# One halving instead of three in the general loop of a nucleus selection

## The chip, the cores and the metric

One core of one Trainium2 chip runs the whole program in one launch. The metric is device time in microseconds of one execution; the median of three runs stands for a kernel.

## The reference, cut to what matters

A graph layer and a mixture-of-experts layer follow each other on x of 3327 rows and 256 columns. Only the selection inside the graph layer is touched. Cut to that:

```
for n in range(2):                               # two steps, s = 0 and s = 1 below
    q = Xa @ W1.T @ W2.T ; k = Xa @ W3.T         # 64 columns
    probs = softmax(q @ k.T)                     # 3327 x 3327
    keep  = the largest probabilities of a row, in order, while the sum before them is < 0.9
    A     = probs * keep, each row divided by its sum
    Xf = R @ Xf ; Xa = A @ Xa                    # R: the given adjacency plus 1, rows normalised
    Z += Xf @ U1[n].T + Xa @ U2[n].T
h = layernorm(X + Z)                             # then x + h, and 8 experts, top 2, with GELU
```

What has to be found for each row is the value of the last kept probability, its level: the largest value v for which the values of at least v sum to 90% of the row.

## The kernel before

Rows go in 26 blocks of 128, one block a round, rows on partitions and the 3327 keys along the free dimension (3328 with one column of padding). A block's logits come from TensorE, ScalarE copies them to L (L558) and makes exponentials E from them (L589, the largest value of a row becomes 16), VectorE finds the level of each row, and `keep` (L854 and L857 in step 0, L857 alone in step 1, where ScalarE did the other half at L612) sets what lies under the level to zero. TensorE then transposes E (L453) and multiplies it with Xa (L465). Beside this it multiplies the adjacency (L497), which keeps it busy while VectorE works. Semaphores and the fixed order of each engine's program set what runs when; there is no planner. TensorE's program has the transposes of block k+1 behind the work of block k, so a late `keep` stops it at L453.

The level is found in three ways.

In step 0 `select` (L754) takes the 40 largest values of a row out of 128 candidates (the 8 largest of each of 16 column groups, L680) and looks in `window` (L694) where their running sum passes the target TT, 90% of the total (L704, L705). If that is not reached before c(3), the value down to which the list is complete, the row is open.

In step 1 the rows are flatter. GpSimd and ScalarE first bisect the bracket [lo, hi] of the level two times with probes (L384 to L398, L592 to L607), VectorE adds a third (`last_probe`, L889), and GpSimd's `aim` (L400) puts a threshold tF into the remaining bracket, so that the level lies some 19 values under it (AIM = 0.4 * 48). `candidates` (L687) sums everything under tF and takes the 8 largest of each group, and `window` looks at the 48 largest.

`any_row` (L732) reduces the flags of the 128 rows to one integer, and `search` (L786) is a loop on the chip: `while` that integer, read with L742, is not zero, it goes round (L790). Nothing is done when all rows are closed. A round has these parts:

- `digest` (L707) takes what the last window said: it closes rows, and moves the ends of the bracket of the open ones. hi becomes the lowest value that the window had seen, with the mass down to it; or lo becomes tF, if tF was already below the level.
- The halvings (L796 to L802), HALVINGS = 3 of them in a row. L797 and L798 take the mean of the bit patterns of hi and lo, L800 sums all values of at least that threshold over the 3328 columns, and `bracket` (L744) moves one end to it.
- L804 to L818 interpolate in the bracket by mass, with the same 19 values of room; where less than that is missing, or the bracket is narrow, the threshold is hi itself.
- `candidates`, `window`, `digest` again, then `any_row` (L823, L824), and `level` (L830) for all rows.
- In step 1 VectorE makes the block's M again with the new level (L827).

The halvings are done for all 128 rows, since the engine works on all partitions at once. GpSimd's and ScalarE's halvings in step 1 use the same constant HALVINGS and are written out apart.

VectorE's order in a round of step 0 is `rows_f` (L859), `largest`, `select`, `sums` (L883, L887), `search`, `keep`, `rows_a` (L874). In step 1 it is `rows_f`, `largest` of block k+3, `select` of block k+1, `sums`, `last_probe` of block k+2, `search`, `keep`, `rows_a`. Behind the graph layer come the second layer norm, the routing and 59 blocks of expert work, each stage behind a barrier of all engines.

Of the kernel before, what the change touches and what calls it, by code (L numbers as in the profile page):

```python
# [6 lines left out]
I32 = mybir.dt.int32  # L7
ALU = mybir.AluOpType
# [19 lines left out]
HALVINGS = 3  # L28
# [43 lines left out]
def build(nc, a, out):  # L72
    ctx = ExitStack()
    with ctx:
        gnn = ctx.enter_context(ExitStack())

        def sb(name, shape, dt=F32):
            return gnn.enter_context(nc.sbuf_tensor(name, shape, dt))
# [142 lines left out]
        M = sb("M", [P, NP])  # L221
# [44 lines left out]
        def e_of(s, i):  # L266

            if s == 0 or i % 4 < 2:
                return E[:, i % 2, :]
            return QK[:, :] if i % 4 == 2 else x0_flat[:, 0:NP]  # L270
# [10 lines left out]
        with nc.Block() as block:  # L281
# [377 lines left out]
            def _(dve):  # L659
                n = [0]  # L660

                def link(ins):
                    n[0] += 1
                    ins.then_inc(ch, 1)
                    dve.wait_ge(ch, n[0])

                def fresh():
                    dve.sem_clear(ch)
                    n[0] = 0

                c = lambda k: sm[:, k:k + 1]
# [15 lines left out]
                def candidates(e, p):  # L687

                    link(dve.scalar_tensor_tensor(M[:, :], e, tF[:, p, 0:1], e, ALU.is_lt, ALU.mult, accum_out=c(6)))
                    for t in range(NP // CW):  # L690
                        last = dve.max(CE[:, p, t * G8:(t + 1) * G8], M[:, t * CW:(t + 1) * CW])  # L691
                    link(last)

                def window(p, W, TT, Fh):  # L694

                    C, v = CE[:, p, :], lev[:, p, 0:1]
                    dve.tensor_reduce(c(1), C[:, G8 - 1:NC8:G8], AX.X, ALU.max)
                    for r in range(W // G8):
                        link(dve.max(U[:, r * G8:(r + 1) * G8], C))
                        if r < W // G8 - 1:  # L700
                            link(dve.match_replace(C, U[:, r * G8:(r + 1) * G8], C, 0.0))
                    dve.tensor_tensor(c(3), U[:, W - 1:W], c(1), ALU.max)
                    link(dve.tensor_tensor_scan(cum[:, 0:W], ones[:, 0:W], U[:, 0:W], Fh, ALU.mult, ALU.add))
                    link(dve.scalar_tensor_tensor(wv[:, 0, 0:W], cum[:, 0:W], TT, U[:, 0:W], ALU.is_ge, ALU.mult))  # L704
                    link(dve.tensor_reduce(v, wv[:, 0, 0:W], AX.X, ALU.max))  # L705
# [26 lines left out]
                def any_row():  # L732

                    link(dve.transpose(flT[:, :], fl[:, :]))
                    link(dve.tensor_reduce(fr[:, :], flT[:, :], AX.X, ALU.max))
                    for q in range(4):
                        last = dve.tensor_copy(fg[0:1, q:q + 1], fr[32 * q:32 * q + 1, :])
                    link(last)
                    link(dve.tensor_reduce(open_i[:, :], fg[:, :], AX.X, ALU.max))
# [4 lines left out]
                def bracket(p, TT):  # L744

                    t = tF[:, p, :]
                    dve.tensor_tensor(gei[:, 0:1], t[:, 1:2], TT, ALU.is_lt)
                    dve.tensor_tensor(gei[:, 1:2], t[:, 1:2], TT, ALU.is_lt)
                    dve.tensor_tensor(geo[:, 0:1], t[:, 1:2], TT, ALU.is_ge)
                    link(dve.tensor_tensor(geo[:, 1:2], t[:, 1:2], TT, ALU.is_ge))  # L750
                    dve.copy_predicated(hiF[:, p, :], gei[:, :], t)
                    link(dve.copy_predicated(loF[:, p, :], geo[:, :], t))
# [33 lines left out]
                def search(s, i):  # L786

                    p, e, total, TT = i % 2, e_of(s, i), S[:, i % 4:i % 4 + 1], c(0)
                    W, Fh, t, hi, lo = WIN if s else WIN0, tF[:, p, 1:2], tF[:, p, :], hiF[:, p, :], loF[:, p, :]
                    with dve.While(still):  # L790
                        fresh()
                        if s == 1:
                            dve.wait_ge(m_ok, i + 1)
                        link(dve.tensor_scalar(TT, total, TOP_P, None, ALU.mult))
                        digest(p, W, TT, Fh)
                        for _ in range(HALVINGS):  # L796
                            link(dve.tensor_scalar(c(6), hi[:, 0:1].bitcast(I32), 0.5, None, ALU.mult))  # L797
                            link(dve.scalar_tensor_tensor(t[:, 0:1].bitcast(I32), lo[:, 0:1].bitcast(I32), 0.5,  # L798
                                                          c(6), ALU.mult, ALU.add))
                            link(dve.scalar_tensor_tensor(M[:, :], e, t[:, 0:1], e,  # L800
                                                          ALU.is_ge, ALU.mult, accum_out=t[:, 1:2]))
                            bracket(p, TT)  # L802

                        link(dve.scalar_tensor_tensor(c(6), hi[:, 0:1], -AIM, TT, ALU.mult, ALU.add))  # L804
                        dve.tensor_tensor(c(7), lo[:, 1:2], hi[:, 1:2], ALU.subtract)
                        link(dve.tensor_tensor(c(6), c(6), hi[:, 1:2], ALU.subtract))
                        link(dve.tensor_scalar(c(7), c(7), 1e-9, None, ALU.max))
                        link(dve.reciprocal(c(7), c(7)))
                        link(dve.tensor_tensor(c(6), c(6), c(7), ALU.mult))
                        link(dve.tensor_scalar(c(6), c(6), 0.0, 0.98, ALU.max, ALU.min))  # L810
                        link(dve.tensor_copy(c(8), hi[:, 0:1].bitcast(I32)))
                        link(dve.scalar_tensor_tensor(c(7), lo[:, 0:1].bitcast(I32), 1.0, c(8), ALU.mult, ALU.subtract))
                        dve.tensor_tensor(c(9), c(6), c(7), ALU.mult)

                        link(dve.tensor_scalar(c(7), c(7), -512.0, None, ALU.is_ge))
                        link(dve.scalar_tensor_tensor(geo[:, 0:1], c(6), 0.0, c(7), ALU.is_le, ALU.max))
                        link(dve.tensor_tensor(t[:, 0:1].bitcast(I32), c(8), c(9), ALU.add))
                        link(dve.copy_predicated(t[:, 0:1], geo[:, 0:1], hi[:, 0:1]))  # L818
                        candidates(e, p)
                        link(dve.tensor_tensor(Fh, total, c(6), ALU.subtract))  # L820
                        window(p, W, TT, Fh)
                        digest(p, W, TT, Fh)
                        link(dve.tensor_scalar(fl[:, 0:1], st[:, p, 3:4], 0.0, None, ALU.is_gt))  # L823
                        any_row()  # L824
                        level(s, i)
                        if s == 1:
                            link(dve.tensor_scalar(M[:, 0:N], e[:, 0:N], lev[:, p, 0:1], STEEP, ALU.subtract, ALU.mult))  # L827
                    fresh()

                def level(s, i):  # L830

                    p, TT, v, Fg, Fe = i % 2, c(0), st[:, i % 2, 0:1], st[:, i % 2, 1:2], st[:, i % 2, 2:3]
                    dve.tensor_tensor(c(2), Fe, Fg, ALU.subtract)
                    dve.tensor_tensor(c(3), TT, Fg, ALU.subtract)
                    link(dve.reciprocal(c(1), v))
                    link(dve.tensor_scalar(sm[:, 2:4], sm[:, 2:4], c(1), None, ALU.mult))
                    dve.tensor_scalar(c(10), c(2), MAGIC, -MAGIC, ALU.add, ALU.add)
                    link(dve.tensor_scalar(c(4), c(3), MAGIC, -MAGIC, ALU.add, ALU.add))
                    dve.tensor_scalar(c(10), c(10), 1.0, None, ALU.max)
                    link(dve.tensor_tensor(c(5), c(3), c(4), ALU.is_gt))  # L840
                    link(dve.tensor_tensor(c(4), c(4), c(5), ALU.add))
                    link(dve.scalar_tensor_tensor(c(4), c(4), 1.0, c(10), ALU.max, ALU.min))
                    dve.reciprocal(c(6), c(10))
                    link(dve.scalar_tensor_tensor(c(8), c(4), v, Fg, ALU.mult, ALU.add))
                    dve.tensor_scalar(lev[:, p, 1:2], c(4), v, c(6), ALU.mult, ALU.mult)
                    dve.tensor_copy(lev[:, p, 0:1], v)
                    link(dve.scalar_tensor_tensor(c(8), S[:, i % 4:i % 4 + 1], 1e-12, c(8), ALU.mult, ALU.max))
                    link(dve.reciprocal(sinv[:, p:p + 1], c(8)))
# [556 lines left out]
```

## Time and profile before

| | us |
|---|---|
| median of 3 runs | 2503.54 |
| lowest and highest | 2500.76, 2503.81 |
| the profiled execution | 2504.8 |
| its span in the profile | 2502.8 |
| PE busy | 2015.0 |
| DVE busy | 1567.8 |
| ACT busy | 1106.6 |
| POOL busy | 813.6 |

In the profile PE is TensorE, DVE VectorE, ACT ScalarE, POOL GpSimd. Step 0 of the graph layer takes up to about 940 us of the span, step 1 up to about 2050 us, the rest is the second layer. A busy share is a mean over stages; which engine holds the others up is to be seen in the idle time of each and what ended it.

### The profile page before, as it was taken

The numbers are of one execution on the slowest core, as the hardware profiler recorded it, in microseconds if no ns is written. First come the engines' busy times: TensorE is split into PE (matmuls) and PEld (weight loads), VectorE is DVE, ScalarE is ACT, GpSimd is POOL, SyncE is SP. The second block draws the span as 40 slices with busy tenths as digits, with TensorE's granted clock in tenths as the row PEclk, the third lists the DMA queues.
The fourth block names the chain that finished last, engine by engine and source line by source line (L and its number), as shares of the span: only waits on it lengthen the run. The fifth ranks groups of instructions, "written<-read, shape, count | busy, mean of one in ns | idle before, by whom it ended". The sixth has DMA issues, their size and how long they took to land. (4 is left out here: it accounts for less than half of the span.)

```text
span 2502.8 us, 33050 instructions
## 1 busy us (share of the span) xinstructions
PE 2015.0 (81%) x10174; PEld 1607.9 (64%) x10174; DVE 1567.8 (63%) x4792; ACT 1106.6 (44%) x1670; POOL 813.6 (33%) x2288
## 2 busy tenths in 40 slices
PE   5899994999999998689999999999971430407998
PEld 4677773777777786476677667766751320407997
DVE  3656568555566551587788778877889839502332
ACT  4333331333333323767767776777671100103443
POOL 0000000000000000467666766676674100072443
PEclk9999996999999999899999999999985765558999
DMA  3111110111111112112111211111100026036886
GB/s 103 56 60 60 60 47 22 51 60 60 60 60 60 60 60 73 55 44 64 60 55 46 64 60 55 46 64 58 43 7 3 9 64 214 13 114 179 208 215 147
DMA packets 72716, 177.47 MB, mean 71 GB/s; under 512 B 8160, under 2 KB 49568, under 8 KB 72224
## 3 DMA queue, kind: packets, MB, share of 16 engines
q1 hardware_dynamic: 61488, 160.25, 20.2%
q0 software_dynamic: 10992, 14.61, 3.0%
q8 instruction: 83, 1.36, 0.2%
q14 instruction: 153, 1.25, 0.2%
HBM read 148.02 MB, written 26.81 MB: 70 GB/s over the span
## 5 line engine op out<-in xcount | busy, mean ns | idle before, releaser
L558 ACT COPY L<-bank 128x512 f32<-128x512 f32 (+1 forms) x416 | 191.1, 516 | 373.5 <-PE bank L514 373.3
L497 PE MATMUL bank<-X,adj 128*128 128x257 f32 x1352 | 351.0, 389 | 0.0
L497 PE MATMUL bank<-Xf,adj 128*128 128x257 f32 x1352 | 350.9, 392 | 0.0
L567 ACT ACTIVATE AT<-bank 128x512 f32<-128x512 f32 (+1 forms) x364 | 196.6, 572 | 325.0 <-PE bank L453 323.9
L465 PE MATMUL bank<-Xa,AT 128*128 128x256 f32 x1352 | 324.7, 383 | 3.9 <-ACT AT L567 3.9
L465 PE MATMUL bank<-X,AT 128*128 128x256 f32 x1352 | 323.2, 380 | 0.0
L497 PEld LDWEIGHTS bank<-Xf,adj 128*128 128x128 f32 x1352 | 250.3, 192 | 93.3 <-issue 59.5
L497 PEld LDWEIGHTS bank<-X,adj 128*128 128x128 f32 x1352 | 247.8, 191 | 90.9 <-issue 57.1
L341 POOL MEMSET st<- 128x1 f32 x52 | 5.2, 99 | 917.9 <-ACT E L589 893.5
L465 PEld LDWEIGHTS bank<-Xa,AT 128*128 128x128 f32 x1352 | 249.3, 192 | 34.3 <-ACT AT L567 5.1
L465 PEld LDWEIGHTS bank<-X,AT 128*128 128x128 f32 x1352 | 247.1, 191 | 29.5
L453 PE MATMUL bank<-ident,E 128*128 128x128 f32 x1040 | 160.5, 283 | 121.7 <-DVE E L857 105.2
L453 PEld LDWEIGHTS bank<-ident,E 128*128 128x128 f32 x1040 | 128.9, 145 | 150.9 <-DVE E L857 107.2
L375 POOL TENSOR_SCALAR pm<-tG,pm 128x1 f32<-128x1 f32 x78 | 224.2, 2874 | 2.6
L514 PE MATMUL bank<-QKn,qw 64*128 64x512 f32 (+1 forms) x416 | 129.3, 586 | 67.7 <-ACT L L558 67.6
L865 DVE TENSOR_SCALAR rinv<-bank 128x1 f32<-128x1 f32 x52 | 8.2, 158 | 249.2 <-PE bank L497 249.2
L857 DVE SCALAR_TENSOR_TENSOR E<-M,lev,E 128x3327 f32<-128x3327 f32 x40 | 147.3, 3684 | 26.0 <-ACT M L612 23.8
L1358 POOL DMA_INDIRECT out<-ys,ids x59 | 92.2, 1562 | 153.0 <-DVE ys L1334 101.9
L574 ACT COPY xT<-bank 128x512 f32<-128x512 f32 x52 | 30.5, 587 | 233.8 <-PE bank L476 233.8
L691 DVE MAX8 CE<-M 128x8 f32<-128x208 f32 x464 | 131.1, 360 | 1.0
L589 ACT ACTIVATE E<-L,nm 128x3327 f32<-128x3327 f32 x40 | 122.5, 3063 | 8.6 <-DVE nm L685 8.5
L680 DVE MAX8 CL<-L 128x8 f32<-128x208 f32 (+1 forms) x416 | 117.3, 360 | 9.3 <-ACT L L558 9.3
(363 smaller groups left out, 3560.7 us busy)
## 6 DMA issues: line engine op xcount, KB each, us to landing
adj<-in_adjT SPq DMA_DIRECT2D x104, 832.0 KB, 4.6
W1u<-in_W1e SPq DMA_DIRECT2D x59, 512.0 KB, 4.3
xgs<-xg SPq DMA_DIRECT2D x59, 129.0 KB, 2.9
h_dram<-hb SPq DMA_DIRECT2D x52, 128.0 KB, 4.6
W2e<-in_W2e SPq DMA_DIRECT2D x1, 4096.0 KB, 17.4
Xf<-in_x SPq DMA_DIRECT2D x1, 3328.0 KB, 12.4
hx<-h_dram SPq DMA_DIRECT2D x26, 128.0 KB, 4.5
xs<-h_dram SPq DMA_DIRECT2D x1, 3328.0 KB, 13.2
```

The lines of the kernel that those rows point to most:

```text
L375: pool.tensor_scalar(q(1), tg[:, 1:2], q(0), None, ALU.is_lt)
L453: last = pe.transpose(psT[n % 2][:, y * P:(y + 1) * P], e[:, (g0 + y) * P:(g0 + y + 1) * P], ident[:, :])
L465: last = pe.matmul(psA[:, 0:D], AT[:, n % NAT, y, :], (Xa1[:, jt, :] if s else X0[:, jt, 0:D]), start=(jt == 0), stop=(jt == T - 1))
L497: last = pe.matmul(psR[n % 2][:, 0:D + 1], adj[:, j // HALF, j % HALF, :], (X0 if n < T else Xf1)[:, j, :], start=(j == 0), stop=(j == T - 1))
L514: pe.matmul(psL[side][:, 0:n * P], qw[half, i % 2, :], keys[:, g0:g0 + n, side, :], start=True, stop=True).then_inc(lg_ps, 1)
L558: act.copy(L[:, :].rearrange("p (j s n) -> p j s n", s=2, n=P)[:, g0:g0 + n, side, :], psL[side][:, 0:n * P].rearrange("p (j n) -> p j n", ...
L567: act.activation(AT[:, n % NAT, 0:w, :], psT[n % 2][:, 0:w * P].rearrange("p (y n) -> p y n", y=w), ACT.Relu).then_inc(t_ev, 1)
L589: act.activation(e_of(s, i)[:, 0:N], L[:, 0:N], ACT.Exp, bias=nm[:, i % 2:i % 2 + 1], accum_out=S[:, i % 4:i % 4 + 1]).then_inc(e_ok, 1)
L680: last = dve.max(CL[:, p, t * G8:(t + 1) * G8], L[:, t * CW:min((t + 1) * CW, N)])
L691: last = dve.max(CE[:, p, t * G8:(t + 1) * G8], M[:, t * CW:(t + 1) * CW])
L857: dve.scalar_tensor_tensor(e, M[:, 0:N], lev[:, i % 2, 1:2], e, ALU.add, ALU.min).then_inc(a_ok, 1)
L1358: pool.indirect_dma_start(out=out, out_offset=bass.IndirectOffsetOnAxis(ap=ids[:, b:b + 1], axis=0), in_=ys[:, b % 2, :], in_offset=None, ...
```

## The change

The loop of three halvings becomes one, written out:

```
-                        for _ in range(HALVINGS):
-                            link(dve.tensor_scalar(c(6), hi[:, 0:1].bitcast(I32), 0.5, None, ALU.mult))
-                            link(dve.scalar_tensor_tensor(t[:, 0:1].bitcast(I32), lo[:, 0:1].bitcast(I32), 0.5,
-                                                          c(6), ALU.mult, ALU.add))
-                            link(dve.scalar_tensor_tensor(M[:, :], e, t[:, 0:1], e,
-                                                          ALU.is_ge, ALU.mult, accum_out=t[:, 1:2]))
-                            bracket(p, TT)
+                        link(dve.tensor_scalar(c(6), hi[:, 0:1].bitcast(I32), 0.5, None, ALU.mult))
+                        link(dve.scalar_tensor_tensor(t[:, 0:1].bitcast(I32), lo[:, 0:1].bitcast(I32), 0.5,
+                                                      c(6), ALU.mult, ALU.add))
+                        link(dve.scalar_tensor_tensor(M[:, :], e, t[:, 0:1], e,
+                                                      ALU.is_ge, ALU.mult, accum_out=t[:, 1:2]))
+                        bracket(p, TT)
```

The constant HALVINGS stays 3, and the bisection on GpSimd and ScalarE in step 1 is as it was. The loop goes on until every row of the block is closed, as before.

## Rows read from the trace of the kernel before

**Rows 1.** Page, busy time in us, share of the span, instructions.
```profile
PE 2015.0 (81%) x10174; PEld 1607.9 (64%) x10174; DVE 1567.8 (63%) x4792; ACT 1106.6 (44%) x1670; POOL 813.6 (33%) x2288
```
**Rows 2.** Stretches: length, busy us (instructions) of each engine, TensorE clock, DMA share, GB/s.
```profile
374.00:411.00 37.00, 0.86 (x5) 0.59 (x4) 33.63 (x125) 0.00 (x0) 0.00 (x0) 0.54 0.07 23
475.00:938.00 463.00, 459.23 (x2294) 363.02 (x2293) 271.75 (x942) 162.10 (x290) 10.21 (x126) 1.00 0.19 59
1880.00:1900.00 20.00, 0.00 (x0) 0.00 (x0) 18.72 (x66) 6.32 (x4) 18.16 (x43) 0.50 0.00 0
```
**Rows 3.** TensorE by time: start us, us, line, tiles, count [idle before, releaser].
```profile
410.41 1.97 PE L453 MATMUL bank<-ident,E 128*128 128x128 f32 x8 [36.14 <-DVE E L857]
...
1928.65 2.92 PE L453 MATMUL bank<-ident,X 128*128 128x128 f32 x12 [55.10 <-DVE X L857]
...
1953.82 2.92 PE L453 MATMUL bank<-ident,E 128*128 128x128 f32 x12 [6.51 <-DVE E L857]
...
2027.01 2.92 PE L453 MATMUL bank<-ident,E 128*128 128x128 f32 x12 [55.16 <-DVE E L857]
```
**Rows 4.** Single lines: op, count, ns min/median/max, first and last start us.
```profile
L742 DVEq TENSOR_LOAD <-open_i x55: 302/305/562, 72.7 to 2022.6; - x55
...
L823 DVE TENSOR_SCALAR fl<-st x3: 153/153/153, 399.7 to 2016.3; 128x1 f32<-128x1 f32 x3
...
L800 DVE SCALAR_TENSOR_TENSOR M<-E,tF x6: 3684/3685/3686, 366.6 to 1992.0; 128x3328 f32<-128x3328 f32 x6
...
L800 DVE SCALAR_TENSOR_TENSOR M<-X,tF x3: 3684/3685/3690, 1884.0 to 1893.6; 128x3328 f32<-128x3328 f32 x3
```
**Rows 5.** VectorE by time, the round in step 0.
```profile
362.07 0.15 DVE L794 TENSOR_SCALAR sm<-S 128x1 f32<-128x1 f32 x1
...
366.20 0.15 DVE L797 TENSOR_SCALAR sm<-hiF 128x1 f32<-128x1 int32 x1
...
375.76 0.15 DVE L797 TENSOR_SCALAR sm<-hiF 128x1 f32<-128x1 int32 x1
...
404.68 1.95 DVE L854 TENSOR_SCALAR M<-E,lev 128x3327 f32<-128x3327 f32 x1 [1.11 <-DVE sinv L848]
```
**Rows 6.** VectorE by time, the first round in step 1.
```profile
1879.46 0.15 DVE L794 TENSOR_SCALAR sm<-S 128x1 f32<-128x1 f32 x1
...
1883.62 0.15 DVE L797 TENSOR_SCALAR sm<-hiF 128x1 f32<-128x1 int32 x1
...
1893.22 0.15 DVE L797 TENSOR_SCALAR sm<-hiF 128x1 f32<-128x1 int32 x1
...
1924.91 3.68 DVE L857 SCALAR_TENSOR_TENSOR X<-M,lev,X 128x3327 f32<-128x3327 f32 x1 [1.11 <-DVE M L827]
```
**Rows 7.** VectorE by time, the second round in step 1.
```profile
1977.92 0.15 DVE L794 TENSOR_SCALAR sm<-S 128x1 f32<-128x1 f32 x1
...
1982.46 3.69 DVE L800 SCALAR_TENSOR_TENSOR M<-E,tF 128x3328 f32<-128x3328 f32 x1
...
1992.03 3.69 DVE L800 SCALAR_TENSOR_TENSOR M<-E,tF 128x3328 f32<-128x3328 f32 x1
...
2023.27 3.68 DVE L857 SCALAR_TENSOR_TENSOR E<-M,lev,E 128x3327 f32<-128x3327 f32 x1 [1.07 <-DVE M L827]
```
**Rows 8.** GpSimd and VectorE by time, around the two rounds in step 1.
```profile
1899.49 0.18 POOL L426 CAST tF<-pm 128x1 int32<-128x1 f32 x1
...
1928.66 0.10 POOL L341 MEMSET st<- 128x1 f32 x1 [20.85 <-DVE X L857]
...
1960.31 3.69 DVE L689 SCALAR_TENSOR_TENSOR M<-E,tF 128x3328 f32<-128x3328 f32 x1 [6.09 <-POOL tF L426]
```
**Rows 9.** VectorE's waits from 411 to 938 us: line waited for, us, times, longest.
```profile
DVE rinv L865 <- PE bank L497: 76.7, 16, 5.9
DVE M L854 <- issue: 17.6, 16, 2.9
```

## The prediction

> **What bounds the kernel now.** I looked first at the busy line of the page: TensorE is busy for 81% of the span, VectorE for 63% [rows 1]. That is a mean, so I went on to stretches. From 475 to 938 us TensorE is busy for 459.23 of 463 us at the full clock and VectorE for 271.75 [rows 2]: step 0 is paced by TensorE, and what VectorE does there costs nothing as long as it is in time. VectorE's waits agree: between 411 and 938 us it waits 16 times, 76.7 us in all, for the adjacency product [rows 9]. Then the question is where the changed lines run at all. They stand in a loop that is entered only where a row is open. The integer that decides is read 55 times [rows 4]. There are 52 blocks, so 52 reads are the first of a block and 3 follow a round: three rounds in the whole execution. L823, once a round, agrees with 3, and L800 with 6 + 3 = 9 sums, three a round [rows 4]. They are at 362, 1879 and 1978 us [rows 5, 6, 7], in three different blocks, so each of these blocks closed in one round. Call them A (step 0), B and C (step 1).
>
> Last I looked at what TensorE does then. From 374 to 411 us it is busy for 0.86 us of 37 and VectorE for 33.63; from 1880 to 1900 us for 0 us of 20 [rows 2]. Its idle time ends with `keep` of just these blocks, after 36.14, 55.10 and 55.16 us [rows 3]. So these three rounds, and nothing of the other 49 blocks, stand on the path that sets the end.
>
> **The change part by part.** It removes two halvings a round and adds nothing to a round.
>
> A: from the first L797 to the third, 375.76 - 366.20 = 9.56 us [rows 5]. B: 1893.22 - 1883.62 = 9.60 us [rows 6]. C: between the first and third L800, 1992.03 - 1982.46 = 9.57 us [rows 7]. That is 4.8 us a halving, of which the sum over 3328 columns has 3.685 us [rows 4], and the eight small ones with their waits the rest. In all 28.73 us, 6 halvings.
>
> What covers it? Nothing. In A TensorE would still be idle for 36.14 - 9.56 = 26.6 us, in B and C for some 45.5 us: the stall stays, shorter, and VectorE is still the last to come, so every microsecond taken from it comes off. Behind A, TensorE sets the pace at once, from an earlier start. Behind B, three things could be late in place of it. GpSimd's threshold for the next block was there at 1899.49 us and is used when `keep` of B is done, at about 1929 us [rows 3, 8]; moved to 1919 us it still has 20 us. GpSimd's bisection of the last block had ended 20.85 us before 1928.66 [rows 8], which leaves 11 us. And the wait of 6.09 us before L689 at 1960.31 [rows 8] is for a chain that begins with VectorE's own last probe, so it moves with it. Between zero (if GpSimd were to grow by all of its margin) and 28.73 us I take 28.73, since the nearest margin is 11 us.
>
> The clock of TensorE is at 0.50 of full, 1.2 GHz, in the stall from 1880 us and at 0.54 in that from 374 us [rows 2]. Could a shorter stall give some of the warming up back? The 12 transposes after 55.10 us of idle time took 2.92 us, and the 12 after 6.51 us took the same 2.92 [rows 3]. The new gaps of 26 and 45 us lie between, so I take nothing. Bounds: 0 to 1 us a stall.
>
> One side effect lies in the 49 blocks that go past the loop: there is less code to jump over. Before L854 VectorE has 17.6 us of idle time in 16 waits that nothing explains, up to 2.9 us [rows 9], just behind the test of the loop. But in that stretch it waits 76.7 us for TensorE [rows 9], so even all 17.6 us would be worth nothing. The Trainium skill (Runtime: NRT & Kernel Launch, section Instruction fetch mechanics) says that a taken branch to a place outside the two pages held forces a fetch before work can go on. By that rule shorter bodies could shorten these waits; the trace has waits at this place, but does not show what they are. By the row or by the rule, the sum stays the same, for TensorE paces there. I take 0, with bounds of -3 and +3 us for everything that other code positions do.
>
> The rest of the program is behind barriers and moves up as a whole. So the profiled execution would take 2504.8 - 28.7 = 2476.1 us. It lay 1.3 us above the median of the runs, 2503.54, from which the same sum gives 2474.8 us.
>
> **The rivals.** *First, the rounds are not enough: a block needs a second one.* This is the case on the other side. Fewer halvings leave a bracket four times wider in bit pattern, the interpolation is straight over it, and if the level of one row then falls outside the window of 40 or 48 values, all 128 rows go round again. The price of a further round is a round less two halvings. In A from L794 to where the next instruction behind the loop's test starts, 404.68 - 362.07 = 42.61, less 9.56: 33.05 us [rows 5]. In step 1, 1924.91 - 1879.46 - 9.60 = 35.85 us (B) and 2023.27 - 1977.92 - 9.57 = 35.78 us (C) [rows 6, 7]. All of it would be on the path. One further round in A gives -28.73 + 33.05 = +4.3 us, 2507.9; one in B or C +7.1 us, 2510.6; two +40 or +43 us, about 2545. So three blocks must all close in one round for any gain: the gain of all three together is less than one further round, and from the first further round on the kernel is slower.
>
> What speaks against it: in A the start is a list of the 40 largest values that was not enough, in 1 block of 26. Ranks so far out are rare there, so the level probably lies not far under the 40th value. Where less than 19 values of size hi are missing, the interpolation is not used and the threshold is hi itself, and the next 40 values are looked at. Then halvings decide nothing. In step 1 the bracket has three halvings behind it when the loop begins, and the same three, the same interpolation and the same 48 values closed 24 of 26 blocks, all with 128 rows. A fourth, and one end moved by the window that failed, starts better than that. With an end next to the level the error of a straight line is small. What speaks for it: the rows in the loop are those with which the interpolation failed once, the values there may be dense or tied, and the profile has nothing of what remained of the bracket. From these I give each block 0.85, A as well, whose bracket is wide but level near. All three: 0.61.
>
> *Second, a wait in place of the one removed.* GpSimd is late for the block after B, or for the last one, when VectorE comes 9.6 us earlier. The trace has 11 us of margin as its smallest [rows 8]. If it used up B's part, the gain would be 19.1 us: 2484.4. Against it: GpSimd's work then runs beside fewer of VectorE's long sums, not more. 0.03.
>
> *Third, the change does not do what it says where it counts.* If the rounds were hidden or not run, the time would stay at 2503.5. The stalls of [rows 3] speak against that: 0.01.
>
> **How the numbers follow.** The forecast 0.61, one further round in A 0.08, one in B or C 0.17, two or more 0.10, a new wait 0.03, no effect 0.01. What a measurement of this kernel can tell from no change is 0.2%, 5.0 us. Faster: the forecast and the new wait, 0.64. Within: one further round in A (+4.3) and no effect, 0.09. Slower: 0.27. The time is that of the likeliest case, 2475 us; its own range is 2471 to 2479, from the run to run spread of 3 us and the small bounds above. The range for 8 in 10 starts a little under that, at 2470, and has to take in one further round, up to 2512 us; it leaves out two or more (0.10).
>
> **What would show it.** In the changed kernel L742 is to be read 55 times, L823 to stand 3 times and L800 3 times. TensorE's idle time before L453 at A, B and C is to be 26.6, 45.5 and 45.6 us, and the stretch from the end of `keep` of C to the end of the span as long as before. A second round shows as a 56th read and a fourth L823, and then L800 counts 4, with a stall of about 60 us (A) or 81 us (B or C). The prediction is wrong if a 56th read appears, or if the reads are 55 and the stalls are shorter by 28.7 us but the span is not.

## The result and the profile after

The changed kernel takes 2474.32 us (median of 4, 2471.01 to 2475.03) against 2502.23 us of the kernel before in the same comparison: 0.9884 of its time, 95% interval 0.987 to 0.9899. The forecast was 2475 us. The profiled execution took 2475.03 us, its span is 2473.0.

The busy line of the page: VectorE has 27.7 us and 60 instructions less than in [rows 1], TensorE the same work.

```profile
PE 2014.0 (81%) x10174; PEld 1607.8 (65%) x10174; DVE 1540.1 (62%) x4732; ACT 1107.4 (45%) x1670; POOL 803.8 (33%) x2288
```

The lines that count the rounds, answering to [rows 4]; the line numbers behind the change are one lower. The test is still read 55 times, the end of a round (L822) stands 3 times, and the sum over 3328 columns (L799) 2 + 1 times instead of 9. No block needs a second round.

```profile
L742 DVEq TENSOR_LOAD <-open_i x55: 302/306/557, 71.0 to 1994.5; - x55
...
L822 DVE TENSOR_SCALAR fl<-st x3: 154/155/155, 389.8 to 1988.3; 128x1 f32<-128x1 f32 x3
...
L799 DVE SCALAR_TENSOR_TENSOR M<-E,tF x2: 3685/3686/3686, 366.2 to 1964.0; 128x3328 f32<-128x3328 f32 x2
...
L799 DVE SCALAR_TENSOR_TENSOR M<-X,tF x1: 3686/3686/3686, 1875.1 to 1875.1; 128x3328 f32<-128x3328 f32 x1
```

TensorE by time, answering to [rows 3]: start us, us, and in brackets the idle time before it and what ended it. The first, second and fourth are A, B and C; the third is the block between B and C.

```profile
400.47 2.92 PE L453 MATMUL bank<-ident,E 128*128 128x128 f32 x12 [26.59 <-DVE E L856]
...
1910.16 2.92 PE L453 MATMUL bank<-ident,X 128*128 128x128 f32 x12 [45.75 <-DVE X L856]
...
1935.34 2.91 PE L453 MATMUL bank<-ident,E 128*128 128x128 f32 x12 [7.00 <-DVE E L856]
...
1998.99 2.91 PE L453 MATMUL bank<-ident,E 128*128 128x128 f32 x12 [44.42 <-DVE E L856]
```

VectorE by time: for A, B and C, where the round begins (L794) and the first instruction behind it, answering to [rows 5, 6, 7].

```profile
361.67 0.15 DVE L794 TENSOR_SCALAR sm<-S 128x1 f32<-128x1 f32 x1
...
394.74 1.95 DVE L853 TENSOR_SCALAR M<-E,lev 128x3327 f32<-128x3327 f32 x1 [1.09 <-DVE sinv L847]
...
1870.39 0.14 DVE L794 TENSOR_SCALAR sm<-S 128x1 f32<-128x1 f32 x1
...
1906.42 3.69 DVE L856 SCALAR_TENSOR_TENSOR X<-M,lev,X 128x3327 f32<-128x3327 f32 x1 [1.11 <-DVE M L826]
...
1959.41 0.15 DVE L794 TENSOR_SCALAR sm<-S 128x1 f32<-128x1 f32 x1
...
1995.25 3.69 DVE L856 SCALAR_TENSOR_TENSOR E<-M,lev,E 128x3327 f32<-128x3327 f32 x1 [1.08 <-DVE M L826]
```

The rounds take 33.07, 36.03 and 35.84 us; before they took 42.61, 45.45 and 45.35. That is 9.54 + 9.42 + 9.51 = 28.5 us, and the span is shorter by 29.8. Where the other 1.3 us are can be read from the starts. The transposes of A start 0.40 us earlier than the round explains, from A to B the program takes 0.87 us longer than before (1469.92 against 1469.05 us, from L453 of A to L794 of B), and from L453 of C to the end of the span 1.78 us less (474.01 against 475.79). In the kernels below, where nothing of that stretch was changed, it is between 472.4 and 475.3 us, so a difference of this size needs no cause in the change.

### The profile page after: what moved, and what is told of

Same layout as the page of the kernel before. It is cut to its first block and busy times, and to the rows that moved or that the text cites. A ratio compares the mean times of both kernels' runs of the same rounds, so it can differ in the third digit from the quotient of the medians.

```text
span 2473.0 us, 32990 instructions
## 1 busy us (share of the span) xinstructions
PE 2014.0 (81%) x10174; PEld 1607.8 (65%) x10174; DVE 1540.1 (62%) x4732; ACT 1107.4 (45%) x1670; POOL 803.8 (33%) x2288
## 5 line engine op out<-in xcount | busy, mean ns | idle before, releaser
L341 POOL MEMSET st<- 128x1 f32 x52 | 5.1, 98 | 905.4 <-ACT E L589 884.0
L453 PE MATMUL bank<-ident,E 128*128 128x128 f32 x1040 | 160.4, 283 | 102.3 <-DVE E L856 85.7
L375 POOL TENSOR_SCALAR pm<-tG,pm 128x1 f32<-128x1 f32 x78 | 218.0, 2795 | 2.6
L453 PEld LDWEIGHTS bank<-ident,E 128*128 128x128 f32 x1040 | 128.8, 145 | 131.4 <-DVE E L856 87.7
L514 PEld LDWEIGHTS bank<-QKn,qw 64*128 64x128 f32 x416 | 48.2, 194 | 117.0 <-ACT L L558 107.0
```

What stands on the lines that cost most here:

```text
L375: pool.tensor_scalar(q(1), tg[:, 1:2], q(0), None, ALU.is_lt)
L453: last = pe.transpose(psT[n % 2][:, y * P:(y + 1) * P], e[:, (g0 + y) * P:(g0 + y + 1) * P], ident[:, :])
L514: pe.matmul(psL[side][:, 0:n * P], qw[half, i % 2, :], keys[:, g0:g0 + n, side, :], start=True, stop=True).then_inc(lg_ps, 1)
```

## Experiments

### One halving more, one less

```
-                        (one halving)
+                        for _ in range(2):
+                            (one halving)
```

> Two halvings in a round instead of one (before: three). Theory (each halving in the three entered rounds lies bare on the path at 4.79 us): 3 rounds, 55 reads, 6 sums, 2474.3 + 14.4 = 2488.7 us. Rival (part of the 28 us came from the shorter code in the 49 blocks that pass the loop, or from a threshold effect such as TensorE's clock): the step from one to two is not half of the step from one to three; under 11 or over 17 us.

Measured: 2488.84 us (2487.38 to 2490.28), 0.9944 of the kernel before (0.9928 to 0.9961). 55 reads. The step from one to two halvings is 14.5 us; that from two to three, to 2503.14 of the kernel before in this comparison, 14.3. It goes by the halving: 3 rounds by 4.79 us is 14.4. The rival, that something beside the halvings changes at one end, falls.

```
-                        (one halving)
```

> No halving in a round at all, the interpolation alone. Theory (the levels lie near an end of the bracket, and the window that failed plus the interpolation are enough in all three blocks): 55 reads, no sum at L799's place, 2474.3 - 14.4 = 2459.9 us. Rival (the one halving that is left is needed in at least one block): 56 reads or more; one further round without halvings costs 28.3 us in A or 31 us in B or C, so 2488 to 2491 us with one, some 2519 with two.

Measured: 2458.61 us (2457.34 to 2459.47), 0.9821 (0.9805 to 0.9837); another 15.7 us off, where 14.4 were expected; the difference of 1.3 us is smaller than the spread of the changed kernel's own runs, 2471.01 to 2475.03. TensorE by time in this kernel:

```profile
395.75 2.92 PE L453 MATMUL bank<-ident,E 128*128 128x128 f32 x12 [21.82 <-DVE E L850]
...
1899.36 2.92 PE L453 MATMUL bank<-ident,X 128*128 128x128 f32 x12 [40.85 <-DVE X L850]
...
1983.40 2.92 PE L453 MATMUL bank<-ident,E 128*128 128x128 f32 x12 [39.33 <-DVE E L850]
```

The stall in A over 3, 2, 1 and 0 halvings is 36.14, 31.42, 26.59 and 21.82 us: a straight line with 4.8 us a step. The 12 transposes behind it take 2.92 us each time, at half the clock (0.50). And the last halving was not needed either: all three blocks close in one round without it.

### The change undone in A alone

```
-                        (one halving)
+                        for _ in range(1 if s else HALVINGS):
+                            (one halving)
```

> Three halvings in step 0, one in step 1: undoes the change in block A alone. Theory (A, B and C add up singly): 2474.3 + 9.6 = 2483.9 us, TensorE's stall in A 36.1 us again, those of B and C as in the changed kernel (45.8 and 44.4). Rival (what A gains is given back later, as TensorE runs ahead of something): within 3 us of 2474.3.

Measured: 2482.56 us (2481.26 to 2483.42), 8.2 us above the changed kernel, where 9.6 were expected. In the profile the stall of A is 36.18 us (9.59 more than in the changed kernel), those of B and C 45.55 and 44.35. The blocks add up singly: from the transposes of A to those of B it takes 1508.87 us, against 1509.69 in the changed kernel, so of what A gains at most 0.8 us is given back on the way to B. The rest of the missing 1.4 us is of the size of the spread between runs.

### A further round, forced

This is the rival of the other side, with its price. The loop is made to go round twice where it is entered.

```
+                    if again:                    # s == 0 in one kernel, block B in the other
+                        link(dve.memset(more[:, :], 1.0))
                     with dve.While(still):
...
-                        link(dve.tensor_scalar(fl[:, 0:1], st[:, p, 3:4], 0.0, None, ALU.is_gt))
+                        if again:
+                            link(dve.tensor_scalar(fl[:, 0:1], st[:, p, 3:4], more[:, 0:1], None, ALU.max))
+                            link(dve.memset(more[:, :], 0.0))
```

> The changed kernel, with the loop of step 0 made to go round once more when it is entered (a flag that is 1 in the first round): a second round in A and nothing else. It computes the same. Theory (a further round is bare on the path, at 33.05 us as worked out from L794 to behind the test, and some 0.5 us for the flag): 56 reads, 4 sums, 2474.3 + 33.5 = 2507.8 us, slower than the kernel before by some 5 us. Rival (TensorE's work after A takes part of it back, or the way back to the loop's head costs much more than the 1.1 us of the way out): under 2500 or over 2512 us.

Measured: 2508.3 us (2506.13 to 2508.79, 10 runs), 1.0022 of the kernel before (1.0012 to 1.0032). First line below.

> The changed kernel, with a second round in B alone. Theory (35.85 us and 0.5 us for the flag, all on the path): 2474.3 + 36.3 = 2510.6 us. Rival (behind B something else is late, so that part of the round is hidden): under 2505 us.

Measured: 2509.94 us (2508.47 to 2511.88, 8 runs), 1.0029 (1.0019 to 1.004). Second line.

```profile
433.94 2.92 PE L454 MATMUL bank<-ident,E 128*128 128x128 f32 x12 [60.72 <-DVE E L864]
```
```profile
1945.61 2.91 PE L454 MATMUL bank<-ident,X 128*128 128x128 f32 x12 [82.54 <-DVE X L864]
```

Both have 56 reads. In A the transposes start 33.47 us later than in the changed kernel (400.47), in B 35.45 us later (1910.16). So the price in the prediction, 33.05 and 35.85 us, holds within 2%, and so does the point at which the change turns: with one further round in A it is 5.4 us slower than the kernel before, with one in B 7.1 us.

### Where the levels lie

Neither the time nor the count of rounds says why no halving is needed. First suspicion: in A the level is just under the 40th value, and a window of 48 values would find it.

```
-WIN0 = 40
+WIN0 = 48
```

> The window of step 0 has 48 values instead of 40 (WIN0 = 48), one halving. Theory (A's open row has its level just under the 40th value, so that the halvings decide nothing there): A is closed by the first window, 54 reads, 2 rounds, TensorE's stall of 26.6 us in A is gone, and the 0.72 us more of VectorE in each of the 26 blocks are hidden behind TensorE: 2474.3 - 27 = 2447 us. Rival (A's level is further out, and the halving finds it): 55 reads, and 2474 to 2476 us.

Measured: 2478.69 us (2478.09 to 2479.69), 55 reads: A is entered as before, with 28.19 us of stall instead of 26.59, and the kernel is 4.4 us slower than the changed one. The theory falls: 8 values more in the window do not close A. The rival's 0 to 2 us were too few as well. The transposes of A start 3.1 us later (403.61 against 400.47), 1.6 us of it the longer stall; where the rest comes from was not looked for. The rival's reason, that the halving finds the level, falls with the run without halvings.

Next, no interpolation: the threshold of a round is hi itself.

```
-                        link(dve.scalar_tensor_tensor(c(6), hi[:, 0:1], -AIM, TT, ALU.mult, ALU.add))
...
-                        link(dve.copy_predicated(t[:, 0:1], geo[:, 0:1], hi[:, 0:1]))
+                        link(dve.tensor_copy(t[:, 0:1], hi[:, 0:1]))
```

> No halving, and in step 0 no interpolation either: the threshold of a round is hi, the lowest value that the window had seen. Theory (the level in A is among the next 40 values under the first window, so that neither halving nor interpolation does anything for it): 55 reads, 2458.6 - 2.3 = 2456.3 us (the interpolation takes 2.50 us from L804 to L689, the copy in its place 0.2). Rival (A's level is further out and was found by interpolation): 56 reads, one round of 26 us more, 2482 us.

Measured: 2457.01 us (2455.95 to 2457.32), 0.9815 (0.9798 to 0.9831), 55 reads, stall in A 19.53 us. The level of A is among the next 40 values below the point down to which the first list was complete.

> The same in both steps: the threshold of a round is always hi. Theory (in B and C the failed window lay well above the level or the threshold under it, and the interpolation is what closes them): 56 reads or more; each further round in step 1 costs 28.7 us, so 2480 us or more. Rival (in B and C too the level is among the next 48 values under hi): 55 reads and 2458.6 - 6.9 = 2451.7 us.

Measured: 2452.15 us (2451.11 to 2453.91), 0.9795 (0.9779 to 0.9812), 55 reads. Here my theory was wrong and its rival right: B and C, too, need neither halving nor interpolation. In all three blocks the level is within one more window under hi.

What ends a list is c(3), the larger of two values: the last of the window, and the largest of the groups' 8th values. Narrower groups move the second and leave the first window's threshold as it was. The next kernels, except the last, have the threshold at hi and no halving.

```
-CW = NP // 16
+CW = NP // 26
```

(CL and CE are also held once instead of twice, to make room.)

> The kernel whose threshold is always hi, with the candidates taken from 26 groups of 128 columns instead of 16 of 208, 8 from each (CL and CE held once, to make room). Theory (what leaves a row open is the limit of 8 from a group, not the length of the window: with a level at the 20th value or so, one of 16 groups has 8 of them now and then, and the list is then complete only down to that group's 8th): A, B and C are closed by the first window, 52 reads, no round; TensorE's stalls of 19.5 us in A and 28.8 of 38.6 and 37.0 us in B and C are gone, against some 2.3 us more of VectorE in a block, hidden but for the last few: 2452 - 77 + 10 = 2385 us, up to 2405 if step 1 does not hide it. Rival (the levels lie beyond the 40th and 48th value): 55 reads, 2452 us and more.

Measured: 2412.54 us (2410.69 to 2413.88), 0.9636 (0.962 to 0.9652). Reads, and TensorE's stalls of over 10 us before L453:

```profile
L742 DVEq TENSOR_LOAD <-open_i x53: 302/305/566, 74.2 to 1928.2; - x53
...
1876.33 2.92 PE L453 MATMUL bank<-ident,X 128*128 128x128 f32 x12 [41.53 <-DVE X L836]
...
1935.48 2.92 PE L453 MATMUL bank<-ident,E 128*128 128x128 f32 x12 [14.43 <-DVE E L836]
```

53 reads: A and C are closed by the first window, B (tile X) is not. Two of the three rounds came from the limit of 8 values from a group. The expected 2385 us were for all three gone; with the 28.8 us of B back it is 2414. The 14.43 us are C's block, which now runs no round: with 37.01 us of stall before and 28.8 for the round some 8 would be left. Of the other 6, VectorE's longer work on narrow groups is some 2.4 and a wait before L836 that nothing explains 3.17.

> The kernel whose threshold is always hi, with a window of 56 values in step 1 instead of 48 and 16 groups as they were (AIM is 0.4 of it, so 22.4). Theory (the limit of 8 from a group keeps the rows open): 55 reads, B and C as they were, 0.7 us more of VectorE in a block of step 1, mostly hidden: 2453 to 2458 us. Rival (the levels lie just beyond the 48th value): 53 or 54 reads, 28.8 us less for each round that goes, 2424 or 2396 us.

```
-WIN = 48
+WIN = 56
```

Measured: 2458.98 us (2458.75 to 2461.28), 55 reads, 1 us over the expected range, with stalls of 40.04 us in B and 38.74 in C: a longer window closes neither. AIM goes up with WIN, from 19.2 to 22.4 values, so the list starts some 3 values higher and by this sum reaches only 5 further down. For C that agrees with the run with 26 groups.

> 32 groups of 104 columns instead of 26. Theory: 52 reads as with 26, and another 1.5 us of VectorE in a block, 2385 to 2400 us: no better than 26 groups. Rival (26 groups still leave a block open): the first of the two with 52 reads, and faster.

Measured: 2412.56 us (2411.84 to 2413.56), 53 reads. The 52 reads that both theory and rival had for this kernel were wrong: B stays open with 32 groups of 104 as well. 44 us more of VectorE's work (1596.8 against 1553.0 us busy) cost nothing against 26 groups: TensorE's stalls are 43.07 us in B and 12.43 in C's block, against 41.53 and 14.43. What keeps B's row open was not found: not the window's 8 values more alone, nor narrower groups alone. The code has a third way that fits both runs. In step 1 a row is open too where the values above the threshold of the first window already reach the target: then the list does not end too early but starts too low, and neither groups nor length help, while hi as the threshold can. No trace holds these values, so this is not shown; both measures together, or another threshold for B's first window, were not tried.

> The kernel before, with its three halvings, and 26 groups. Theory (no round is entered): the time of the run with 26 groups and no halving, within 4 us; the change is then worth nothing. Rival (rounds are still entered): 14.4 us or more slower than that run, some 9 to 10 us a round more than the changed kernel's.

Measured: 2428.69 us (2426.1 to 2431.33), 0.97 (0.9684 to 0.9717). The three halvings are in it, and they cost time where a round is left, in B:

```profile
L742 DVEq TENSOR_LOAD <-open_i x53: 302/306/571, 73.9 to 1947.4; - x53
...
1895.61 2.92 PE L453 MATMUL bank<-ident,X 128*128 128x128 f32 x12 [58.47 <-DVE X L857]
```

It lies 16.15 us above the kernel with 26 groups and no halving; three halvings (14.4) and the interpolation (2.3) in the one round of B make 16.7. The expected zero was wrong because B's round stayed.

## Why the prediction was right

- *Which rounds run, and that they lie bare.* The count of 55 reads, 52 and 3, gave the number of rounds, and TensorE's idle time that they are on the path. Each of the removed halvings came off with its full time; the runs with two and with no halving show that as a straight line, and the run with the change undone in A shows the sum to be one of single blocks.
- *The size.* 28.73 us was the sum of the three terms; the rounds shrank by 28.5 and the medians differ by 27.9. Stalls of 26.6, 45.5 and 45.6 us were named, and 26.59, 45.75 and 44.42 are there. The last is 1.2 us off the forecast, and a term of TensorE's own is the reason: its clock came back later in the block between B and C. That block's first transposes start at 1953.82 us before and at 1935.34 after. From some 3.2 us behind this start, before and after, in the form of [rows 2] (third from the end is the clock):

```profile
1957.00:1959.00 2.00, 2.00 (x13) 1.77 (x12) 0.00 (x0) 0.37 (x1) 1.58 (x8) 1.00 0.00 0
```
```profile
1938.50:1940.50 2.00, 2.00 (x6) 1.62 (x5) 0.00 (x0) 0.39 (x1) 1.58 (x8) 0.50 0.00 0
```

  In stretches of 0.25 us the clock is at half for 3.2 us behind the start before and for 5.6 us after. 2.4 us more at half speed are 1.2 us more of work, so TensorE stood idle for 1.2 us less and still waited for VectorE: C's transposes start 9.54 us earlier counted from that block's. In the kernel with a second round in B the clock was at half for 2.9 us there, and C's stall is 45.75 us.
- *The clock.* The prediction took nothing for it, since 12 transposes took 2.92 us behind a long and behind a short idle time. That reading could not tell: the 12 lie whole in the part at half clock, and what differs is how long that part goes on. Behind A, B and C it is 3.7, 4.4 and 5.1 us before and 4.5, 3.5 and 3.4 us after. Half of the differences is at most 0.4, 0.5 and 0.8 us, within the 0 to 1 us a stall that the prediction had as bounds, though they go both ways.
- *Covers.* The threshold for the block after B was there at 1887.32 us, 22.8 us before it could be used (20 were expected), and the wait before L689 is 6.06 us instead of 6.09. GpSimd was to have 11 us of margin left before L341; it has more:

```profile
1910.16 0.10 POOL L341 MEMSET st<- 128x1 f32 x1 [17.87 <-DVE X L856]
```

  17.87 us instead of 20.85 [rows 8]: in the kernel before it had also waited beside the sums that the change removes (see the last section), so it ended earlier too.
- *The code of the blocks that pass by.* VectorE's unexplained waits before `keep` (L854, now L853) went from 17.6 to 14.8 us between 411 and 938 us, and over all of step 0 they are 22.8, 17.4 and 8.4 us with three, one and no halving. At most 1.2 us of that shows in TensorE: without the last halving the transposes of A start 4.72 us earlier (395.75 against 400.47), no more than the halving in A, and from there to those of B it takes 1503.61 us against 1509.69, 4.9 of it the halving in B. What these waits are stays open.
- *The rival.* No block needed a second round. Its price was right, as the two forced rounds show. The reason that I gave for the chance was right for A in that the threshold is as good as hi, and wrong in where: I had the level just beyond the 40th value, but in A and C it was a group with 8 large values that ended the list. For B and C I had expected the halving to matter a little and the interpolation to do the work; neither does any. The 0.85 a block were a guess of the right sign on a mechanism that I did not have: that no block needed a second round came out by luck, as far as these reasons go. The chances also do not follow from one another: by 0.85 a block alone one further round in A would have 0.11, one in B or C 0.22 and two or more 0.06, where the prediction has 0.08, 0.17 and 0.10 without saying why.

The kernel with 26 groups and the threshold at hi beats both, with 2412.5 us, 3.6% under the kernel before. On other data a threshold that goes down by one window a round can need many rounds where a level is far from hi; with the halvings the bracket shrinks whatever lies in it. That was not tried on other inputs.

## What to carry to other kernels

For a loop whose rounds depend on the data, count in the trace how often its test is read and its body run before pricing an edit in it: here 3 of 52 blocks carry the whole effect, and a saving of 28.5 us stands against 33 to 36 us for a single round more. Then ask why it is entered at all. The limit of the list, not the search, was worth most: 26 groups took away two of the three rounds and 40 us, for 32 us more of VectorE's work (1520.9 to 1553.0 us busy), of which most lay hidden behind TensorE.

## What the runs showed of the hardware

GpSimd's small instructions wait for VectorE's long ones with two operands. In the kernel before, a 128x2 subtraction (L377), elsewhere 0.19 us, took 3.62 us when it began with one of the sums of 3.69:

```profile
1884.13 3.62 POOL L377 TENSOR_TENSOR dG<-tG,loG 128x2 f32<-128x2 f32 x1
```
```profile
1875.00 0.19 POOL L377 TENSOR_TENSOR dG<-tG,loG 128x2 f32<-128x2 f32 x1
```

The second line is the changed kernel, where the same instruction came just before the sum at 1875.05; there the next one, L378, took 3.64 us. The Trainium skill (SBUF — State Buffer, section Who interferes with whom) says that a VectorE instruction with two inputs in SBUF contends with a GpSimd instruction that reads SBUF, over a port pair that the two share and that one holds at a time. The trace agrees: the round of B has four long instructions of this form before the change (three sums and L689) and two after it, and beside them GpSimd has four instructions of 3.3 to 3.7 us before and two of 3.6 and 3.9 us after. A memset, which reads nothing, took its 0.10 us beside the third sum. So removing long sums of VectorE shortens GpSimd's chain as well: counted from the start of B's round, GpSimd ended 6.4 us earlier against VectorE's 9.4.

TensorE's granted clock stays at 0.50 for a while after each stall, and not for longer after a long one: in the changed kernel for 5.6 us behind a stall of 7.00 us and for 3.4 us behind one of 44.42. In eight of the traces it was 2.9 to 6.2 us. What sets this time was not found.

Taking the 8 largest costs 360 ns over 208 columns, 277 over 128 and 251 over 104, which as a straight line is some 0.14 us for each instruction and 1 ns a column. Worked out from this, 26 groups cost some 2.4 us more in a block of step 1: 1.4 are the fixed part of ten more instructions, and 0.9 the window's passes over 208 candidates instead of 128.
